# Preparation loads and clearings rearranged, and the experts and the last layer joined into one program per engine

### What does this kernel compute?

```python
x = L0_attn_x
xn = _layernorm(x)
# layer 0: attention over the 512 tokens of a batch (16 heads of 8), plus a mixture of 8 experts, top 2
q, k, v = (xn @ W.T + b for W, b in ((Wq, bq), (Wk, bk), (Wv, bv)))
attn = softmax(q k^T / sqrt(128)); att = (attn v) @ Wo.T + bo
xf = xn * rsqrt(mean(xn * xn) + eps) * ln_w
vals, idx = top_k(xf @ Wg + bg, 2); w = softmax(vals)
moe = sum over the 2 chosen experts e of w_e * ((silu(xf @ W1a_e + b1a_e) * (xf @ W1b_e + b1b_e)) @ W2_e + b2_e)
x = x + att + moe
xn = _layernorm(x)
# layer 1: attention among the 16 heads of one token (with rotary sin and cos), plus a gated MLP
q = xn @ Wq + bq; k, v = split((xn @ Wdown + bdown) @ Wup + bup)
att = softmax(einsum('bthd,btgd->bthg', q, k) / sqrt(8)) v @ Wout + bout
mlp = fp4_linear(silu(fp4_linear(xn, w_gate)) * fp4_linear(xn, w_up), w_down)   # both operands rounded to FP4 blocks
x = x + att + mlp
```

### What was edited?

In the preparation the 6 MB clearing of the experts' rows (`xs` from `blank`) becomes eight pieces, one behind the writes of each chunk; the five router constants move from ACT's queue to a later place in SP's queue with a semaphore of their own; the loads of x are awaited in three groups and their statistics taken in three lots, the last one inside the first chunk's step; GpSimd no longer clears all of KS to ones but only its three maximum rows, behind the last chunk; the clearing of QZ's first buffer moves ahead of the first scales and that of its second behind the last chunk; batch 0's KS and QZ loads are split over the steps 1, 3 and 5. In the attention the output weights are awaited where they are used. The experts and the last layer share one block: each engine runs on from one to the other, the last layer's weights, bias parts and constants are prepared among the experts' steps, and batch 0's expert rows are loaded by one plain DMA and added on DVE. Changes of indentation are not shown.

```diff
@@ -162,11 +162,11 @@

-def load_qk(eng, QZ, KS, s_qk, b, p, which):
+def load_qk(eng, QZ, KS, s_qk, b, p, which, halves=(0, 1)):

...
         src = (qscr, kscr)[n][bass.ds(b, 1)].rearrange("b h r x t -> h (b r) (x t)")
-        for hp in range(2):
+        for hp in halves:
             row = hp * KROWS
...
@@ -211,12 +211,13 @@
         loads = [(ident, a["ident"]), (wq, a["WqT"]), (wk, a["WkT"]), (wv, a["WvT"]), (wg, a["Wg"]), (lnw, a["lnw"]),
-                 (bqk, a["bqk0"]), (bv, a["bv"].to_broadcast([P, F])), (bg, a["bg"].to_broadcast([P, E])),
-                 (tok2, a["tok2"]), (iota, a["iota"].to_broadcast([P, E])), (tri, a["tri"]), (every, a["every"]),
+                 (bqk, a["bqk0"]), (bv, a["bv"].to_broadcast([P, F])), (bg, a["bg"].to_broadcast([P, E]))]
+        router_loads = [(tok2, a["tok2"]), (iota, a["iota"].to_broadcast([P, E])), (tri, a["tri"]), (every, a["every"]),
                  (slot0, a["slot0"].to_broadcast([P, NS]))]

-        s_w, s_x, s_hn, s_one = sem("weights_loaded"), [sem("first_x_loaded"), sem("x_loaded")], sem("half_neg_set"), sem("ones_set")
-        s_frame, s_vframe = sem("frames_set"), sem("value_frame_zero")
+        s_w, s_wr, s_hn, s_one = sem("weights_loaded"), sem("router_weights_loaded"), sem("half_neg_set"), sem("ones_set")
+        s_x = [sem(f"x_loaded{n}") for n in range(3)]
+        s_zero, s_frame, s_vframe = sem("query_frame_zero"), sem("frames_set"), sem("value_frame_zero")
         s_st, s_sm, s_var, s_ps = sem("stats_ready"), sem("small_step"), sem("var_ready"), sem("pool_step")
...
@@ -236,7 +237,7 @@
                     sp.dma_start(x_tok[:, c * TT:(c + 1) * TT, :],
-                                 a["x"][c].rearrange("(i p) f -> p i f", p=P)).then_inc(s_x[min(c, 1)], 16)
+                                 a["x"][c].rearrange("(i p) f -> p i f", p=P)).then_inc(s_x[min((c + 1) // 2, 2)], 16)

...
@@ -246,13 +247,18 @@
                         sp.wait_ge(s_scr[0], WRITES)
-                        sp.wait_ge(s_frame, 3)
-                        load_qk(sp, QZ, KS, s_qk, 0, 0, (0, 1))
-                sp.dma_start(xs, a["blank"]).then_inc(s_cleared, 16)
-                pipelined(sp, B, 2, 2, 0, step)
+                        load_qk(sp, QZ, KS, s_qk, 0, 0, (1,))
+                    if edge in (3, 5):
+                        sp.wait_ge(s_zero, 1)
+                        load_qk(sp, QZ, KS, s_qk, 0, 0, (0,), (edge // 2 - 1,))
+                    part_rows = span(c, NS * CH // B)
+                    sp.dma_start(xs[part_rows, :], a["blank"][part_rows, :]).then_inc(s_cleared, 16)
+                for dst, src in router_loads:
+                    sp.dma_start(dst[:, :], src).then_inc(s_wr, 16)
+                pipelined(sp, B, 2, B, 0, step)
                 for p in range(2):
                     sp.wait_ge(s_scr[p], WRITES * B // 2)
-                sp.wait_ge(s_cleared, 16)
+                sp.wait_ge(s_cleared, 16 * B)

...
@@ -262,7 +268,6 @@
                     nc.scalar.mul(dst, unit_col[:, :].to_broadcast([P, dst.shape[1]]), 0.0).then_inc(done, 1)
-                zero(QZ[:, 1].rearrange("p a s t -> p (a s t)"), s_frame)
                 act.wait_ge(s_w, 16 * len(loads))
...
@@ -295,15 +300,17 @@
                               unit_col[:, :].unsqueeze(2).to_broadcast([P, 2, TT * H]), 1.0).then_inc(s_frame, 1)
+                zero(QZ[:, 1].rearrange("p a s t -> p (a s t)").bitcast(FP32), s_frame)

...
                 nc.gpsimd.memset(half_neg, -0.5).then_inc(s_hn, 1)
+                nc.gpsimd.memset(QZ[:, 0, :, :, :].rearrange("p a s t -> p (a s t)").bitcast(FP32), 0.0).then_inc(s_zero, 1)
                 link = Chain(pool, s_ps)
...
                 def scales(n, at):
-                    pool.wait_ge(s_var, min(n, 2))
+                    pool.wait_ge(s_var, min(n, 3))
                     nc.gpsimd.tensor_tensor(rstd[:, at], var_eps[:, at], half_neg[:, at], ALU.pow).then_inc(s_rstd, 1)
...
@@ -312,14 +319,14 @@
                 scales(1, slice(0, TT))
-                nc.gpsimd.memset(KS[:, :, :, :], 1.0).then_inc(s_frame, 1)
-                nc.gpsimd.memset(QZ[:, 0, :, :, :], 0.0).then_inc(s_frame, 1)
                 scales(2, slice(TT, 3 * TT))
...
                     if edge == 1:
-                        scales(3, slice(3 * TT, NT))
-                    pool.wait_ge(s_rms, 3 if edge is None or edge >= 3 else (edge + 3) // 2)
+                        scales(3, slice(3 * TT, 5 * TT))
+                    if edge == 3:
+                        scales(4, slice(5 * TT, NT))
+                    pool.wait_ge(s_rms, 4 if edge is None or edge >= 5 else (edge + 3) // 2)
                     pool.wait_ge(s_xn, c + 1)
...
@@ -332,7 +339,11 @@
                                             ALU.subtract).then_inc(s_q3, 1)
-                pipelined(pool, B, 2, 2, 2, step)
+                pipelined(pool, B, 2, 4, 2, step)
+                pool.wait_ge(s_q3, B)
+                two_ones = 1.0 + 0x3F80 * 2.0 ** -23
+                nc.gpsimd.memset(KS[2 * KROWS:2 * KROWS + MROWS, :, :, :].rearrange("p a s t -> p (a s t)").bitcast(FP32),
+                                 two_ones).then_inc(s_frame, 1)
                 pool.wait_ge(s_rows, B)
...
@@ -376,21 +388,24 @@
                 norm(0, 0, first=True)
-                dve.wait_ge(s_x[1], 16 * (B - 1))
-                with dve.Fori(1, B) as c:
-                    for i in range(TT):
-                        moments(c * TT + i)
-                dve.wait_ge(s_st, NT)
-                variance(slice(TT, NT), s_var)
+                dve.wait_ge(s_x[1], 16 * 2)
+                for r in range(TT, 3 * TT):
+                    moments(r)
+                dve.wait_ge(s_st, 3 * TT)
+                variance(slice(TT, 3 * TT), s_var)
+                dve.wait_ge(s_x[2], 16 * (B - 3))
+                for r in range(3 * TT, 6 * TT):
+                    moments(r)
                 dve.wait_ge(s_w, 16 * len(loads))
-                dve.wait_ge(s_rms, 2)
+                dve.wait_ge(s_rstd, 2)

                 def step(c, p, turn, edge):
-                    if edge == 2 - 1:
-                        norm(c + 1, 1 - p, late=True)
+                    if edge == 2:
                         dve.wait_ge(s_rms, 3)
-                    elif edge is None or edge < B - 1:
-                        norm(c + 1, 1 - p, late=edge is None or edge >= 1)
+                    if edge is None:
+                        dve.wait_ge(s_rms, 4)
+                    if edge is None or edge < B - 1:
+                        norm(c + 1, 1 - p, second=edge == 0, late=edge is None or edge >= 1)
                     dve.wait_ge(s_v, c + 1)
...
@@ -407,7 +422,12 @@
                                             ALU.subtract).then_inc(s_k3, 1)
-                pipelined(dve, B, 2, 2, 2, step)
+                    if edge == 0:
+                        for r in range(6 * TT, NT):
+                            moments(r)
+                        dve.wait_ge(s_st, NT)
+                        variance(slice(3 * TT, NT), s_var)
+                pipelined(dve, B, 2, 4, 2, step)

...
@@ -639,10 +661,10 @@
                     rows = x_tok[:, span(b, TT), :]
+                    pool.wait_ge(s_w, 32)
                     nc.gpsimd.tensor_tensor(rows, rows, bo[:, :].unsqueeze(1).to_broadcast([P, TT, F]), ALU.add).then_inc(s_xb, 1)
...
                 nc.gpsimd.memset(w[:, :, :], 0.0).then_inc(s_wfr, 1)
-                pool.wait_ge(s_w, 32)
                 values(0, 0, False)
...
@@ -865,6 +887,7 @@
                 def project(b, use):
+                    pe.wait_ge(s_w, 32)
                     pe.wait_ge(s_oT, b + 1)
...
@@ -872,7 +895,6 @@

-                pe.wait_ge(s_w, 32)
                 for u in range(4):
...
@@ -915,24 +937,81 @@

-def experts():
-    with stage() as (st, sem):
+class Layer1Constants:
+    def __init__(self, st, sem):
         def t(name, shape, dt=FP32):
-            return sb(f"{name}_e", shape, dt, st)
+            return sb(f"{name}_c", shape, dt, st)
+        self.wqkv = t("wqkv", [P, 3 * F])
+        self.wdT, self.up, self.bd1 = t("wdT", [LAT, P]), t("up", [LAT + 1, 2 * F]), t("bd1", [LAT + 1, 1])
+        self.bias32 = t("bias32", [1, 4 * F])
+        self.brest, self.bpart = t("brest", [1, 2, 4 * F]), t("bpart", [1, 3, 4 * F], BF16)
+        self.bias3, self.ones3 = t("bias3", [3, 4 * F], BF16), t("ones3", [3, P], BF16)
+        self.wo, self.col, self.half_neg = t("wo", [P, F]), t("col", [P, 2]), t("half_neg", [P, TT])
+        self.hq, self.y0 = t("hq", [P, 2, 2, 3 * P]), t("y0", [P, TT, 2, F])
+        self.s_aw, self.s_fr = sem("attention_weights_loaded"), sem("frames_set")
+        self.s_wp, self.s_wb, self.s_bs, self.s_b3 = (sem("weight_products"), sem("weight_product_ready"), sem("bias_step"),
+                                                      sem("bias_rows_loaded"))
+    def load(self, sp):
```

(153 more changed lines are left out.)

1311 lines of the change are left out of this document (639 added, 672 removed).

### What did one profiled run look like?

How to read it: one execution, slowest core, us unless ns; L and a number is a source line. 1 busy time by engine, 2 the same in 40 slices (tenths; PEclk the granted TensorE clock), 3 DMA queues, 4 the chain that set the end, 5 groups by cost and what they waited for, 6 DMA issues and landing times. The chain is left out here.

```text
span 1159.2 us, 17326 instructions
## 1 busy us (share of the span) xinstructions
PE 957.0 (83%) x4773; PEld 538.5 (46%) x4773; DVE 860.3 (74%) x1402; ACT 705.0 (61%) x1277; POOL 661.7 (57%) x616
## 2 busy tenths in 40 slices
PE   0663799998999999999499899989248999999994
PEld 0442123333333333332277677767125767767773
DVE  5457778786888788787277777777148999999992
ACT  2455166675777677677477677766126677677752
POOL 6643143433344331113257777777448999999894
PEclk9877599999999999999799999999659999999996
DMA  9263030302122130300243444342051111010000
GB/s 303 54 138 82 25 70 16 75 27 62 34 51 57 35 64 1 55 2 2 89 131 109 132 138 138 111 122 67 27 66 19 23 28 24 10 19 10 10 6 14
DMA packets 78177, 70.84 MB, mean 61 GB/s; under 512 B 14329, under 2 KB 68860, under 8 KB 77244
## 3 DMA queue, kind: packets, MB, share of 16 engines
q1 hardware_dynamic: 62652, 54.97, 18.5%
q0 software_dynamic: 13440, 14.56, 5.7%
q10 hardware_dynamic: 2016, 0.50, 0.2%
HBM read 50.86 MB, written 24.96 MB: 65 GB/s over the span
## 5 line engine op out<-in xcount | busy, mean ns | idle before, releaser
L739 DVE TENSOR_REDUCE mx_a<-ps 128x1 f32<-128x512 f32 x512 | 324.1, 683 | 88.1 <-PE ps L816 87.6
L681 ACT ACTIVATE PR_a<-ps 128x512 f32<-128x512 f32 x512 | 272.4, 601 | 116.5 <-PE ps L836 109.8
L816 PE MATMUL ps<-KS,QZ 96*128 96x512 bf16 x512 | 205.3, 403 | 25.4 <-DMA KS<-kscr 12.8
L836 PE MATMUL ps<-QZ,KS 99*128 99x512 bf16 x512 | 196.7, 389 | 9.9 <-ACT PR_a L681 8.5
L156 POOL TENSOR_TENSOR mrow_a<-nm_a,unit_col 16x128 bf16<-16x128 f32 x32 | 12.4, 389 | 264.8 <-ACT nm_a L687 264.8
L1326 POOL TENSOR_TENSOR pv<-ex,qkv 128x2048 f32<-128x2048 f32 x32 | 150.6, 4707 | 11.6 <-ACT ex L1565 11.6
L848 PE MATMUL ps<-PR_a,VA 128*32 128x512 f32 x1024 | 140.4, 621 | 0.7 <-ACT PR_a L681 0.7
L816 PEld LDWEIGHTS ps<-KS,QZ 96*128 96x128 bf16 x512 | 50.6, 99 | 190.0 <-DVE mx_a L739 128.4
L979 POOL TENSOR_TENSOR w_lo_e<-raw_e,w_hi_e 128x512 fp32r<-128x512 f32 x69 | 89.2, 1307 | 62.4 <-ACT w_hi_e L1007 62.1
L1647 PE MATMUL ps<-prod,ident 128*128 128x256 f32 x512 | 114.2, 381 | 8.1 <-issue 7.6
L985 POOL DMA_INDIRECT ytok<-yt_e,dest_e x92 | 94.1, 1023 | 31.5 <-issue 23.5
(11 more groups left out here) (236 smaller groups left out, 1779.2 us busy)
## 6 DMA issues: line engine op xcount, KB each, us to landing
QZ<-qscr SPq DMA_DIRECT2D x96, 64.0 KB
xs<-in_blank SPq DMA_DIRECT2D x1, 6072.0 KB, 24.0
xt_e<-xs SPq DMA_DIRECT2D x23, 264.0 KB, 3.8
raw_e<-in_W1a SPq DMA_DIRECT2D x23, 256.0 KB, 2.8
raw_e<-in_W1b SPq DMA_DIRECT2D x23, 256.0 KB, 3.3
raw_e<-in_W SPq DMA_DIRECT2D x23, 256.0 KB, 3.6
x_tok<-ytok POOLq DMA_DIRECT2D x16, 256.0 KB, 5.1
qscr<-part_p SPq DMA_DIRECT2D x16, 192.0 KB, 2.8
```

What stands on the lines that cost most here:

```text
L681: nc.scalar.activation(PR[:, u % 2, j, :], ps[:, pos % 3, :], ACT.Exp, scale=scale).then_inc(s_pr, 1)
L739: nc.vector.reduce_max(mx[:, g % 2, col:col + 1], ps[:, max_bank(g, u, i), :], AX.X).then_inc(s_mxr, 1)
L816: nc.tensor.matmul(ps[:, max_bank(g, u, i), :], q[:, qt * P:(qt + 1) * P], kk, start=True, stop=True).then_inc(s_mxp, 1)
L836: nc.tensor.matmul(ps[:, pos % 3, :], k[:, kt * P:(kt + 1) * P], q, start=True, stop=True).then_inc(s_sc, 1)
```

### How fast was the old version?

| what | before |
|---|---|
| median of 3 runs (lowest to highest) | 1158.86 us (1155.29 to 1160.38) |
| profiled execution, own time | 1160.93 us |
| span of its profile | 1159.2 us |
| PE busy | 957.0 us (83%) |
| DVE busy | 860.3 us (74%) |
| ACT busy | 705.0 us (61%) |
| POOL busy | 661.7 us (57%) |
| preparation, first instruction to last DVE step of the router | 0 to 116.8 us |
| last layer, first POOL instruction to end | 837.2 to 1159.2 us |

### What was predicted before the run?

The prediction took latency, not busy time, to bound the kernel at three places where most engines stand idle. Its terms, 19 + 3 + 12 - 1.5 = 32.5 us off 1158.9, gave 1126 us, range 1114 to 1141 us.

### Faster or slower?

Faster: a run takes 2.6% less time than it did.

The changed kernel took 1126.76 us (median of 4 runs, 1123.11 to 1130.51) against 1157.07 us (4 runs, 1153.93 to 1160.38): ratio 0.9738, 95% interval 0.9686 to 0.979. It is 30.3 us faster.

What follows compares the result with a forecast made beforehand.

Steps and rivals of the forecast that it cites:

- The start of the preparation: Preparation: first matrix work no longer waits for the last small constant behind the 6 MB clearing; 19 us gained.
- the last lot of statistics: Preparation, chunk 0's step: DVE takes this lot there, an estimated 4 us, which shrinks the gain behind chunk 0.
- the spread loads: Preparation: spreading the loads of QZ and KS gives some of the shrunken gain back; no size given.
- The cut-up clearing and DVE's added work as a danger: Preparation: strongest way to no gain, eight chunks each 2.5 us longer (20 us); with idle stretch staying, about 1158 us.
- The start of the attention: Attention's first matmul: waits for the output bias until 121.3 us; waiting at the use gives 3 us.
- The passage to the last layer: Between experts and last layer: one program lets batch 0's rows load near 830 us, statistics start near 836 us; 12 us.
- The forecast 8.5 us from scatter to statistics: Passage to the last layer: last scatter ends at 827.5 us, first statistics start near 836 us in one program.
- The weights' preparation among the experts' steps: Experts' steps: moving the weights' preparation there costs PE and DVE about 1.5 us.
- The last layer carries the whole gain to the end: Last layer: GpSimd bounds it, so the earlier start carries to the end; no separate size.

### Why was the prediction right in its sum, and where one of its steps fell short?

The main cause of the 30.3 us is the preparation. Its last logits, on which the router works, come at 77.9 us instead of 99.3 us by the two profiles, 21.4 us earlier. With the preparation alone changed the kernel took 1139.0 us against 1154.6 us (ratio 0.9879, 0.9821 to 0.9937), and the logits came at 79.4 us. Within the preparation two things had to go together: the wait of the first matmul for constants stuck behind the 6 MB clearing, and GpSimd's fillings of two tiles ahead of the scales of chunk 1. The rest of the 30.3 us comes from the passage between the experts and the last layer and, less, from the start of the attention.

**The start of the preparation (forecast 19 us, measured 21.4 us): right in size, short in its cause.** The prediction said that the first matmul waits for the last small constant, stuck behind the 6 MB clearing, and that taking the router's constants out of that wait starts chunk 0 near 12 us and chunk 1 near 20 us. The marks came so: 11.4 us, and chunk 1's last normalising step at 19.9 us. But for chunk 1 it named only the order of DVE's statistics, and no wait for GpSimd. With only the constants taken out of the wait, the first matmul moved from 31.4 to 12.0 us and the router started 4.2 us earlier, no more; the time did not change clearly (ratio 0.9976, 0.9945 to 1.0006). Chunk 1's normalising started at 30.5 us behind GpSimd's scales, and those behind two fillings of 6.9 us each and the single lot of statistics. With those fillings put back into the changed kernel the last logits came 11.1 us later, and it took 1140.9 us against 1153.0 us (ratio 0.9878, 0.9853 to 0.9904) where the changed kernel has 0.9738. The prediction never priced the fillings; it got their gain by taking chunk 1's start from the order of DVE's work alone.

The 19 us don't follow from its own figures either: they give 19.4 us for chunk 0 and 11.4 us for chunk 1, less 4 us for the last lot of statistics, plus an unpriced gain from the spread loads. The gain did not shrink behind chunk 0 as it said. The store of v, the product of each chunk that DVE takes over, came 17.1 us earlier at chunk 0, 19.2 us at chunk 1 and 21.7 us at the last.

The parts are worth what they are only in this order: the constants first 4.2 us, the fillings last 11.1 us. The 6.1 us that remain of the 21.4 us fall to the spread loads (ACT's wait for the writes of k went from 7.2 to 1.9 us), the lots of statistics, ACT's clearing of 7.0 us moved out of the start and the cut clearing together. Only the last was run by itself: with the clearing whole again the last logits came 1 to 3.5 us later, which is hardly more than the scatter. For the four profiles with the changed preparation have them at 77.9 to 80.5 us, and the changed kernel's is the earliest of them; by the latest the gain is 18.8 us and the fillings' part 8.5 us.

**The cut-up clearing and DVE's added work as a danger (each chunk 2.5 us longer): did not come.** From the first to the last store of v the seven chunks took 59.4 us before (38.4 to 97.8) and 54.8 us after (21.3 to 76.1), 0.7 us less a chunk; in the three other profiles with the changed preparation they took 56.0 to 57.7 us, still less than before. The last lot of statistics, estimated at 4 us, took DVE 3.4 us (24.8 to 28.1), and it did show: ACT waits up to 6.1 us at chunk 1 for GpSimd, whose scales wait for that lot.

**The start of the attention (forecast 3 us, measured 3.3 us): right.** From the end of the router's last DVE step to the first matmul it took 4.5 us before (116.8 to 121.3) and 1.2 us after (95.4 to 96.6), with the output bias no longer awaited there. With only the preparation changed it was still 4.6 us, and the matmul was released by the load of the output bias.

**The passage to the last layer (forecast 12 us, measured 14.7 us): right mechanism, sized too small.** The prediction took the stretch of about 8 us in which nothing ran for the border between two programs and not for the scatters' completion. From the last scatter to the first statistics it took 20.9 us before and 6.3 us after. With two blocks again and all else changed it took 14.3 us and the kernel 1135.2 us; with batch 0's rows by two accumulating DMAs again it took 11.0 us. So the border is worth 8.0 us and the plain load 4.7 us; the other 2 us are the last layer's constants, which GpSimd filled from 837.2 to 839.1 us ahead of its first load of the rows and now fills among the experts' steps. The forecast 8.5 us from scatter to statistics allowed too much for the plain load, which was in 3.4 us after its issue, itself 1.3 us behind the scatter.

**The weights' preparation among the experts' steps (forecast 1.5 us lost): about as forecast.** From the first transpose of the experts' rows to the start of the last scatter, three profiles with the old experts took 254.0, 256.0 and 255.2 us and five with the new ones 256.5, 256.3, 256.8, 257.4 and 256.1 us, 1.5 us more in the mean.

**The last layer carries the whole gain to the end**: 310.8 us before and 311.2 us after from its first statistics to the end. The prediction gave as the reason that GpSimd bounds that layer; no run tests this, and in that stretch of the kernel before PE, DVE and GpSimd were busy for 267.9, 265.0 and 268.9 us.

The sum of the forecast was 32.5 us, the marks give 37.4 us, and the timed medians 30.3 us. The marks belong to one execution each; the attention alone, from its first matmul to the last copy of the MLP weights, took between 439.0 and 448.2 us in the eight profiles, though its code differed in the place of one wait alone, and a scatter of that size covers the difference. By the marks three of the gains were forecast 5.4 us too small together, and one of them from an incomplete cause. That the sum lies 2.2 us from the timed difference is therefore in part luck.

### What carries over to other kernels?

A wait that ends last hides the one that ends next: before pricing the removal of a wait, look for what the following stage was released by, and when that would have been ready without it; here the two lay within a microsecond, one alone gave 4 us, and both together with the rest 21 us. Fill constant tiles on GpSimd outside the stretch in which its small results are awaited, and away from DVE's `tensor_scalar` steps. Where one part of a program ends in GpSimd's scatters and the next begins with their result, run the engines on in one block and load the first piece by a plain DMA.

### What did the runs show of the hardware that was not expected?

- A GpSimd memset can stop DVE up to its end. A DVE `tensor_scalar` on 8 float32 elements a partition took 11.17 us, from within a first memset of 6.9 us to the end of a second, and 0.17 us in the changed kernel. The same line on 28 elements took 3.22 us in the kernel before and 2.31 us with the constants alone moved, in both up to the end of the second memset. Not every DVE instruction was held: a `tensor_tensor` started in the same memset took 0.17 us, and the kernel before ran its `bn_stats` beside the memsets in about 1.0 us for four. By the Trainium skill (SBUF — State Buffer, "Who interferes with whom") DVE in a two-port mode and GpSimd contend for one pair of ports, and the one that comes second is blocked until the first is through. The trace agrees, and adds that DVE was not let in between the two memsets.
- At the end of a block whose last GpSimd instructions were scatters, GpSimd sat idle for 9.71, 9.71 and 9.76 us in three profiles, with no DMA moving in most of it; without the border its wait for the same scatters was 1.58 us, so that the border is worth about 8 us. But 1.1 us lay at the end of the preparation, where GpSimd had issued no DMA (116.8 to 117.9 us), and 2.0 us at the end of the attention, from the start of ACT's last copy to the first load (564.8 to 566.8 us), where GpSimd had been idle for 14.6 us and had issued its last scatter at 425.6 us. What GpSimd does in that time wasn't shown; that it belongs to its own DMAs and was hidden at the attention's end is only argued.
- A GpSimd memset's time went by the elements of a partition, not by bytes or partitions: the same bytes of QZ took 6.92 us as 8192 bfloat16 elements and 3.51 us as 4096 float32 elements, and KS on three partitions with 4096 float32 elements each took 3.51 us as well.
- An 11.5 KB load on ACT's queue landed 23.4 us after its issue while SP's clearing of 6 MB ran, though the two queues are different ones; a load of 64 KB issued 0.2 us after the clearing was still in after 5.9 us, the next, 0.8 us after it, took 23.4 us. By the Trainium skill (DMA: Bandwidth & Descriptors, "Issuing engines are not separate DMA queues") transfers of all engines run on the same 16 DMA engines; the trace agrees, and the same load issued ahead of the clearing's pieces, on SP's queue, took 3.4 us. The two loads of 64 KB in the kernel before:

```profile
tri_p<-in_tri ACTq DMA_DIRECT2D x1, 64.0 KB, 5.9
every_p<-in_every ACTq DMA_DIRECT2D x1, 64.0 KB, 23.4
```
